# Looks of 512 columns for two groups at once in a recommendation tower

## The edit

- A look now serves one table for two groups: 16 matmuls of 512 columns. Pairs are groups (1, 2), (3, 4) and (5, 6); groups 0 and 7 keep looks of 256 columns, two tables to a unit.
- A match still has 2048 elements a partition, now 4 parts x 512 samples; each of the two match buffers holds half of a look's parts.
- All groups look up ten tables; the extra gathers and their transposes are gone.
- `turned` is one tensor for both groups of a pair, without pads; a gram has 27 rows instead of 32.
- For the splits ScalarE copies the raw table into PSUM as well, and VectorE subtracts from there. `raw_ps` has one place.
- The opening looks only at group 0 while tables are split.
- Within a pair: the looks come among the first group's turns, then its grams, then the second group's turns among layers; layers 2 and 3 of the pair's first group stand among the looks of the next pair. Layer 1 of both groups of a pair comes before the second group's grams.

The diff, cut to its core; in the lists of TensorE, ScalarE and SyncE, and in VectorE's, only the lines after the change are shown:

```diff
+def look_units(groups):
+    alone = LOOKS // 2
+    yield from ((0, 0, 2 * q) for q in range(alone))
+    for g in range(1, groups - 1, 2):
+        yield from ((g, g + 1, r) for r in range(LOOKS))
+    yield from ((groups - 1, groups - 1, 2 * q) for q in range(alone))
...
-        match = [sbuf(f"match{b}", [P, PARTS, N], fp32r) for b in range(2)]
-        look_ids = [sbuf(f"look_ids{b}", [P, 2, N], int16) for b in range(ID_SLOTS)]
+        match = [sbuf(f"match{b}", [P, PARTS * N], fp32r) for b in range(2)]
...
-        turned = [sbuf(f"turned{b}", [D, N * FEATURES + ROW - FEATURES]) for b in range(2)]
+        turned = sbuf("turned", [D, 2, N * FEATURES])
...
-        look_ps = [psum(f"look_ps{b}", [P, 2, N]) for b in range(2)]
+        look_ps = [psum(f"look_ps{b}", [P, 2 * N]) for b in range(2)]
         mid_ps = [psum(f"mid_ps{b}", [P, BANK]) for b in range(3)]
-        layer_ps = [psum(f"layer_ps{b}", [P, 2, N]) for b in range(2)]
+        layer_ps = psum("layer_ps", [P, 2, 2, N])
         row_number_ps = psum("row_number_ps", [P, PARTS])
+        raw_ps = layer_ps[0:table_rows].rearrange("p h o n -> p (h o n)")
...
+        IN_GROUP = TURNS + STEPS
         def turn_number(g, k):
-            return mid_place["turn", g, k]
+            return IN_GROUP * g + (k if k < TURNS - 1 else TURNS + 1)
         def gram_number(g, k):
-            return mid_place["gram", g, k]
-        def extra_number(g):
-            return mid_place["extra", g, 0]
+            return IN_GROUP * g + (TURNS - 1 + k if k < 2 else TURNS + k)
...
-                after(sp, tables_split, r - RAWS + 1)
+                after(sp, raw_copied, r - RAWS + 1)
...
+            for r in range(ID_SLOTS):
+                load_look_ids(pair_unit(1, r))
             sp.dma_start(dense[:, N:], dense_t[:, N:]).then_inc(dense_rest_in, 16)
+            load_look_ids(pair_unit(1, 5))
+            repack(0)
+            load_look_ids(pair_unit(1, 6))
             sp.dma_start(w1_dense_sum[:], w1_dense[:, 0, :]).then_inc(w1_dense_in, 16)
             sp.dma_start(w1_dense_second, w1_dense[:, 1, :]).then_inc(w1_dense_in, 16)
+            load_look_ids(pair_unit(1, 7))
             sp.dma_start(w1_pairs_sb[0:CHUNK_ROWS], w1_pairs).then_inc(weights_in, 16)
+            load_look_ids(pair_unit(1, 8))
             sp.dma_start(b1_sb[:], b1).then_inc(weights_in, 16)
             sp.dma_start(w2_sb[:], w2).then_inc(weights_in, 16)
             sp.dma_start(b2_sb[:], b2).then_inc(weights_in, 16)
             sp.dma_start(w3_sb[:], w3).then_inc(weights_in, 16)
+            load_look_ids(pair_unit(1, 9))
+            for g in range(1, last, 2):
+                if g > 1:
+                    repack(g - 1)
                     store_y(g - 2)
+                    for r in range(ID_SLOTS, LOOKS):
+                        load_look_ids(pair_unit(g, r))
+                for r in range(ID_SLOTS):
+                    load_look_ids(next_unit(g, r))
+                repack(g)
+                store_y(g - 1)
+            repack(last - 1)
+            store_y(last - 2)
+            store_y(last - 1)
+            repack(last)
+            store_y(last)
...
-                g = j // TILES
-                if j % TILES == 0 and g in EXTRA:
-                    if j == 0:
-                        pool.wait_ge(index_in, 16)
-                    after(pool, extra_turned, EXTRA.index(g))
-                    for t in range(TILES):
-                        pool.indirect_dma_start(
-                            out=extra[:, t, :], out_offset=None, in_=tables[LOOKED[LOOKS - 1]],
-                            in_offset=bass.IndirectOffsetOnAxis(ap=index[:, j + t, COLUMNS - 1:COLUMNS], axis=0),
-                        ).then_inc(extra_in, 16)
...
-            def look(g, r):
-                number, pair = look_number(g, r), pair_number(g, r // 2)
-                if g == 0 or r == LOOKS - 1:
-                    pe.wait_ge(tables_split, r + 1)
-                after(pe, looked, pair - 1)
-                pe.wait_ge(match_ready, number + 1)
-                for c in range(PARTS):
-                    for part in (table_high, table_low):
-                        last = nc.tensor.matmul(look_ps[pair % 2][:, r % 2, :], part[0:table_rows, r, c, :],
-                                                match[number % 2][0:table_rows, c, :],
-                                                start=(c == 0 and part is table_high),
-                                                stop=(c == PARTS - 1 and part is table_low))
-                last.then_inc(look_done, 1)
+            def look(u):
+                one, two, r = units[u]
+                for i in range(2):
+                    if one == 0 and two == 0:
+                        pe.wait_ge(tables_split, r + i + 1)
+                    if i == 0:
+                        after(pe, looked, u - 1)
+                    pe.wait_ge(match_ready, 2 * u + i + 1)
+                    if one == two:
+                        found = match[i][0:table_rows].rearrange("p (c n) -> p c n", n=N)
+                        for c in range(PARTS):
+                            for part in (table_high, table_low):
+                                end = nc.tensor.matmul(look_ps[u % 2][:, i * N:(i + 1) * N], part[0:table_rows, r + i, c, :],
+                                                       found[:, c, :], start=(c == 0 and part is table_high),
+                                                       stop=(c == PARTS - 1 and part is table_low))
+                    else:
+                        found = match[i][0:table_rows].rearrange("p (c n) -> p c n", n=2 * N)
+                        for c in range(HALF):
+                            for part in (table_high, table_low):
+                                end = nc.tensor.matmul(look_ps[u % 2][:], part[0:table_rows, r, i * HALF + c, :],
+                                                       found[:, c, :], start=(i == 0 and c == 0 and part is table_high),
+                                                       stop=(i == 1 and c == HALF - 1 and part is table_low))
+                    end.then_inc(match_used, 1)
...
-                    pe.wait_ge(looked, pair_number(g, LOOK_PAIRS - 1) + 1)
+                    pe.wait_ge(mid_out, turn_number(g, UNITS - 1) + 1)
+                    pe.wait_ge(looked, units_until(g))
                     pe.wait_ge(dense_put, g + 1)
-                if k == STEPS // TILES and g + 1 == groups:
+                if k == STEPS // TILES:
                     pe.wait_ge(mid_out, turn_number(g, TURNS - 1) + 1)
...
+                        sample = turned[:, g % 2, n:n + FEATURES]
+                        end = nc.tensor.matmul(
+                            mid_ps[number % 3][s * ROW:s * ROW + FEATURES, i * FEATURES:(i + 1) * FEATURES],
+                            sample, sample, start=True, stop=True)
+                end.then_inc(gram_done, 1)
...
             pe.wait_ge(identity_made, 1)
+            look(0)
+            turn(0, 0)
+            look(1)
+            turn(0, 1)
+            turn(0, 2)
+            look(2)
+            turn(0, 3)
+            look(3)
+            turn(0, 4)
             turn(0, 5)
+            look(4)
             turn(0, 6)
+            pe.wait_ge(dense_in, 16)
+            gram(0, 0)
+            gram(0, 1)
+            look(pair_unit(1, 0))
             turn(0, 7)
+            gram(0, 2)
+            gram(0, 3)
+            look(pair_unit(1, 1))
+            for g in range(1, last, 2):
+                look(pair_unit(g, 2))
+                turn(g, 0)
+                if g > 1:
+                    layer2(g - 2)
+                look(pair_unit(g, 3))
+                turn(g, 1)
+                if g > 1:
+                    layer3(g - 2)
+                for r in range(4, 9):
+                    look(pair_unit(g, r))
+                    turn(g, r - 2)
+                look(pair_unit(g, 9))
+                gram_steps(g)
+                if g == 1:
                     pe.wait_ge(dense_rest_in, 16)
                     pe.wait_ge(weights_summed, 1)
                     pe.wait_ge(weights_in, WEIGHT_DMAS)
+                layer1(g - 1, 0)
+                turn(g + 1, 0)
+                layer1(g - 1, 1)
+                turn(g + 1, 1)
+                look(next_unit(g, 0))
+                layer2(g - 1)
+                turn(g + 1, 2)
+                turn(g + 1, 3)
+                layer3(g - 1)
+                layer1(g, 0)
+                turn(g + 1, 4)
+                layer1(g, 1)
+                turn(g + 1, 5)
+                look(next_unit(g, 1))
+                turn(g + 1, 6)
+                gram_steps(g + 1)
+            layer2(last - 2)
+            turn(last, 0)
+            look(alone_unit(last, 2))
+            layer3(last - 2)
+            turn(last, 1)
+            look(alone_unit(last, 3))
+            turn(last, 2)
+            look(alone_unit(last, 4))
+            turn(last, 3)
+            layer1(last - 1, 0)
+            turn(last, 4)
```

(199 more changed lines are left out.)

311 lines of the change are left out of this document (63 added, 248 removed).

## The program it belongs to

```python
e = jnp.stack([tbl_0[ids[:, 0]], ..., tbl_25[ids[:, 25]]], axis=1)         # 2048 x 26 x 128
combined = jnp.concatenate([dense[:, None, :], e], axis=1)                 # 2048 x 27 x 128
interactions = jnp.einsum('bnd,bmd->bnm', combined, combined)
z = jnp.concatenate([dense, interactions[:, _TRIU_I, _TRIU_J]], axis=1)    # 351 products a sample
h = jnp.concatenate([z, dense], axis=1)                                    # 2048 x 607
h = jnp.maximum(h @ W_top1 + b_top1, 0.0)                                  # 607 x 512
h = jnp.maximum(h @ W_top2 + b_top2, 0.0)                                  # 512 x 256
y = h @ W_top3                                                             # 256 x 1
```

## Baseline

| | before |
|---|---|
| device time, median of 3 | 383.45 us (383.42 to 385.15) |
| profiled execution: time | 384.17 us |
| profiled execution: span | 382.2 us |
| TensorE matmul busy | 335.4 us (88%), 6088 instructions |
| VectorE busy | 184.2 us (48%) |
| ScalarE busy | 124.8 us (33%) |
| GpSimd busy | 259.7 us (68%) |
| TensorE look matmuls | 2 x 608 |
| VectorE matches | 76, 2286 ns each |
| GpSimd gathers into `rows` | 256, 970 ns each |
| mean granted TensorE clock | 0.973 |

### Its profile

One profiled execution on the slowest core, in us unless ns is written; L12 is line 12 of the kernel. 1 busy time (PEld: TensorE's weight loads), 2 busy tenths in 40 slices (PEclk: granted clock), 3 DMA queues, 4 the chain that ended last, 5 costly groups with the idle time before them and its releaser, 6 DMA issues.

```text
span 382.2 us, 13200 instructions
## 1 busy us (share of the span) xinstructions
PE 335.4 (88%) x6088; PEld 301.5 (79%) x6088; DVE 184.2 (48%) x90; ACT 124.8 (33%) x215; POOL 259.7 (68%) x275
## 2 busy tenths in 40 slices
PE   0788867686799899999799999999999999999995
PEld 0778757676788789889788898889888898888774
DVE  3899990337442297227532497227824396200000
ACT  2343441242223341334233341324222343324211
POOL 4877877777777777777777777777777777760200
PEclk9999995799899999999899999999999999999999
DMA  7766536944422445126421445125432533250400
GB/s 203 174 166 175 147 80 163 283 153 121 117 73 57 156 114 138 51 58 203 132 73 50 157 122 130 57 57 196 109 101 56 190 82 82 92 175 22 161 17 0
DMA packets 31460, 44.86 MB, mean 117 GB/s; under 512 B 17843, under 2 KB 23219, under 8 KB 31406
## 3 DMA queue, kind: packets, MB, share of 16 engines
q1 hardware_dynamic: 22038, 26.32, 22.9%
q0 software_dynamic: 8576, 17.44, 17.2%
q10 hardware_dynamic: 792, 0.26, 0.4%
HBM read 33.50 MB, written 10.49 MB: 115 GB/s over the span
## 4 chain that ended last, share of the span: by engine, by line
PE 56%; POOL 28%; issue 10%; DMA 3%; DVE 2%; ACT 1%; ACTq 0%; DVEq 0%
POOL rows L324 27%; PE look_ps L354 20%; PE mid_ps L392 10%; PE layer_ps L410 10%; PE layer_ps L419 7%; PE mid_ps L366 5%; PE layer_ps L407 3%; DVE match L523 2%; POOL extra L335 2%; DMA rows<-in_table,index 1%; DMA index<-in_index 1%; PE layer_ps L427 1%; ACT hidden L602 0%; ACT hidden L596 0%; ACTq L216 0%
## 5 line engine op out<-in xcount | busy, mean ns | idle before, releaser
L324 POOL DMA_INDIRECT rows<-in_table,index x256 | 248.2, 970 | 81.8 <-issue 75.0
L523 DVE TENSOR_TENSOR match<-look_ids,row_number_ps 125x2048 fp32r<-125x2048 int16 x76 | 172.6, 2286 | 141.5 <-PE look_ps L354 135.4
L354 PE MATMUL look_ps<-match,table_high 125*128 125x256 f32 x608 | 159.9, 299 | 19.3 <-DVE table_low L531 17.5
L354 PE MATMUL look_ps<-match,table_low 125*128 125x256 f32 x608 | 153.7, 289 | 0.0
L354 PEld LDWEIGHTS look_ps<-match,table_high 125*128 125x128 f32 x608 | 120.7, 198 | 24.0 <-issue 14.3
L354 PEld LDWEIGHTS look_ps<-match,table_low 125*128 125x128 f32 x608 | 120.8, 199 | 0.2 <-issue 0.2
L392 PEld LDWEIGHTS mid_ps<-turned 128*32 128x32 f32 x4096 | 46.3, 111 | 18.1 <-issue 14.5
L392 PE MATMUL mid_ps<-turned 128*32 128x27 f32 x4096 | 55.5, 197 | 4.9 <-ACT turned L580 1.5
L366 PE MATMUL mid_ps<-identity,rows 128*128 128x128 f32 x256 | 42.1, 289 | 16.6 <-DMA rows<-in_table,index 14.0
L565 ACT COPY turned<-look_ps 128x512 f32<-128x512 f32 (+1 forms) x40 | 31.8, 795 | 71.7 <-PE look_ps L354 71.7
L576 ACT COPY turned<-mid_ps 128x512 f32<-128x512 f32 x64 | 42.7, 673 | 26.2 <-PE mid_ps L366 25.8
(11 more groups left out here) (25 smaller groups left out, 52.1 us busy)
## 6 DMA issues: line engine op xcount, KB each, us to landing
scratch<-grams SPq DMA_DIRECT2D x8, 864.0 KB, 3.8
look_ids<-in_look_rows SPq DMA_DIRECT2D x40, 128.0 KB
rows<-in_table,index POOLq DMA_INDIRECT x256
scratch<-grams SPq DMA_DIRECT2D x8, 416.0 KB, 5.1
pairs<-scratch SPq DMA_DIRECT2D x88, 29.2 KB
grams<-in_table SPq DMA_DIRECT2D x4, 448.0 KB
pairs<-in_table SPq DMA_DIRECT2D x3, 448.0 KB
hidden<-in_table SPq DMA_DIRECT2D x3, 448.0 KB
```

Of the source, the lines that this page charges most:

```text
L324: pool.indirect_dma_start(out=rows[j % 2][:, at, :], out_offset=None, in_=tables[GATHERED[at]], in_offset=bass.IndirectOffsetOnAxis(ap=ind ...
L354: last = nc.tensor.matmul(look_ps[pair % 2][:, r % 2, :], part[0:table_rows, r, c, :], match[number % 2][0:table_rows, c, :], start=(c == ...
L523: nc.vector.tensor_tensor(match[number % 2][0:table_rows], look_ids[b][0:table_rows, r % 2].unsqueeze(1).broadcast_to(shape), row_number_p ...
```

## On the chip

The kernel now needs 14.5% more time.

| | before | after |
|---|---|---|
| device time, median of 4 | 383.44 us (382.82 to 385.15) | 443.38 us (436.71 to 444.95) |
| ratio | | 1.145 (95% interval 1.132 to 1.158) |
| span of the profiled execution | 382.2 us | 434.9 us |
| TensorE matmul busy | 335.4 us (88%) | 347.5 us (80%) |
| PE matmuls and transposes | 6088 | 5664 |

The kernel became 14.5% slower.

The account below looks back on a forecast made before the run. Three engines press together, the middle TensorE-bound, so the gain is at the ends. First pair done near 138 us, two more to 309, last group to 346, tail about 26: span 372, device time 373 us, range 363 to 383.

Parts of the forecast that it names:

- TensorE's work hardly changes; it is fed earlier: Whole kernel: wide matmuls save about 6 us, four more looks add 7.6, dropped transposes save about 1.5; gathers come sooner.
- 85.5 us: Middle of the kernel: estimated time for each pair of groups, no better than two groups before.
- to the end of group 0's grams: Opening: splits stand behind one group's looks alone, so group 0's grams finish near 53 us.
- last group's looks, turns and grams: After the three pairs: these, with group 6's layers, take 37 us, from 309 to 346 us.
- behind the last gram: Kernel's end: from last gram piece to span's end, 28.8 us before, about 26 with no other layer work between.
- the middle of the old kernel bound by TensorE: Old kernel, 220 to 260 us: TensorE busy 39.23 of 40 us at full granted clock, so TensorE-bound.
- The splits out of PSUM leave GpSimd alone: Table splits: VectorE reading PSUM should no longer stretch GpSimd's gathers; about nine stretches of roughly 0.75 us, 7 us, removed.
- the 17 us: GpSimd's gather stream could end 17 us earlier: eight extra gathers, 10 us, and about nine stretches, 7 us, removed.
- The third look of a pair waits for ScalarE: Pair's looks: third waits until ScalarE, behind the last gram piece, empties the first look's bank, about 1.4 us.
- the 12 ns for each of 480, 6 us: Looks: matmuls take 119 ns against 107 for their columns; if 12 ns are per instruction, 480 wide ones save about 6 us.
- The other side as I named it: VectorE holds up 30 wide looks; late ids and halved clock add 5 to 6 us a pair; about 390 us; slower 0.07.

## Review

### Why the prediction was wrong

I forecast 373 us, 3% faster, and the kernel took about 440 us, 14.5% slower.

**The main cause.** The change put the four gram steps of a group in a run, with one turn of 8 short instructions among them, where looks and layer work had stood between. A gram step is 64 float32 products, 128 matmuls and 128 weight loads, done in 1.8 us. TensorE's instructions arrive in batches of 256, and inside a run a new batch comes only every 3.5 us: in the grams of group 3 the packets that load them started at 206.47, 210.17 and 213.77 us, and work resumed at 208.87, 212.52 and 215.98. So TensorE stood still inside every run, with nothing that it waited for but its own instructions: the idle that the profile calls issue ahead of gram matmuls went from 0.9 to 31.8 us, of which 27.3 are such gaps, 21 of them, and 4.5 stand in front of a run, where TensorE waits for ScalarE's last copy. Behind several of these idles the granted clock fell to its lower level: it was 0.50 from 260 to 264 us, right behind the grams of group 4, and the mean fell from 0.973 to 0.933, which is 58 us at the lower level instead of 21. Work that had no part in the grams then ran slower: a wide look, 3.65 us of matmuls, took 6.19 us at 260.19. Over the whole span, which grew by 52.7 us, TensorE's idle grew by 40.6 us (46.8 to 87.4) and its busy time by 12.1, with 424 matmuls fewer. Three measurements show the cause. Putting only the gram steps of the old kernel in a run cost 37 us (383.9 to 420.8). Leaving out half of the gram matmuls, at most 29 us of work, took 52 us from the new kernel (to 388.2) and nothing from the old one (383.8), so that 57 us of distance became 4.4. Spreading the steps again, with layer 1 kept in time, gave back 22 us of the 57 (to 418.0), with gaps still left where two steps met. A first spreading, which put a look and half of layer 1 ahead of the last gram step, gained nothing (440.1): the gaps shrank to 13.4 us, but layer 1 waited longer for the dot products to come back through DRAM.

The Trainium skill says in "Runtime: NRT & Kernel Launch", Instruction fetch mechanics, that instructions are refilled in blocks of 16 KiB, 256 instructions, while the current ones run, and that crossing into the next block is mostly hidden. The trace agrees with the block: 44 packets of 16.4 KB for 11,328 instructions. It is hidden here only where other work stands between the gram steps; in a run the measurement decides, and it cost 0.2 to 2.2 us a block, in 12 of 21 cases 1.4 or more. In "TensorE: Matmul & The Clock Gate", Part 1, the skill says that idleness throttles the array's clock and activity releases it; the 0.50 behind the grams agrees.

**The step that failed: "TensorE's work hardly changes; it is fed earlier".** That sentence held two groups to 85.5 us, no more than before, and put the new order of the gram steps at nothing. At 1.8 us a step and 0.4 us a turn, the two runs of a pair would take 15.3 us. In the pair of groups 3 and 4 they took 24.5, from 204.4 to 216.4 and from 246.0 to 258.5. In the kernel before, no gram step is followed at once by another; a turn, a look or part of a layer always stands behind it, so its 1.8 us held only in that company. I read the duration and not the neighbours. Stage by stage, from the ends of the grams of groups 0, 2, 4, 6 and 7:

| stage | forecast, us | in the trace of the kernel after, us |
|---|---|---|
| to the end of group 0's grams | 53 | 60.6 |
| pair of groups 1, 2 | 85.5 | 97.2 |
| pair of groups 3, 4 | 85.5 | 100.7 |
| pair of groups 5, 6 | 85.5 | 104.4 |
| last group's looks, turns and grams | 37 | 42.9 |
| behind the last gram | 26 | 29.1 |

Idle of missing instructions is 21.1 of the 45.8 us by which the three pairs are too long, and 1.5 of the 7.6 us of the first stage. The rest of the pairs is not divided: the lower clock, VectorE's matches and late ids (12.3 us of VectorE's waits in all) have parts in it. The first stage's chain shows a gathered tile that took 7.7 us to land and then VectorE's matches and splits until 43.3 us. Behind the last gram the work ran as forecast, layer 1 starting 10.8 us later instead of 13.3 (in the old kernel it started at 366.77 us, not at 367.40 as the forecast read), and the lower clock, which fell in the last run of grams and lasted from 405.0 to 422.1 us, took that back.

A second reading failed with it. The forecast called the middle of the old kernel bound by TensorE, as it was busy 98% there; half of its gram matmuls left out, 27 us of busy time less, gave no time at all, since its turns then waited 39.7 us for gathers instead of 14.0.

**What held.** The splits out of PSUM leave GpSimd alone: beside a split a gather takes 0.94 us instead of up to 1.99. But the 17 us that this and the eight dropped gathers free (GpSimd was busy with gathers for 242.1 us instead of 256.5) were never used, since the turns came late: GpSimd waited 46.4 us for TensorE to free `rows`, against 2.7 us before. The third look of a pair waits for ScalarE, 1.68 us at 260.19 where the forecast had 1.4: 1.08 us of copy stands on the chain at 158.36 and 259.07, and the copy of a wide look takes 1198 ns against 789. A wide matmul starts 229 ns behind the last (14 steps from 52.11 to 55.32 us) and a narrow one before 121 ns (14 steps from 199.97 to 201.66), so the 12 ns for each of 480, 6 us, were sized rightly.

**The other side as I named it** was VectorE pacing the wide looks, late loads of the looks' ids and a halved clock in the gaps, about 390 us. Its parts are real but second: with the grams spread, early ids gave 7 us (418.0 to 411.0) and matches of half the length 12 us more (to 398.8). In the kernel after itself neither gave anything (440.8 and 440.2 us). There the idle by issue before grams had grown instead (35.4 and 38.8 us against 31.8) and the granted clock was lower (0.895 and 0.899 against 0.933 in the profiled executions); that these took what the edits gave fits, but was not isolated. With all three edits the kernel was still 15 us slower than the one before, its steps still meeting in places; what the rest is was not measured. Nor was the division of the loss between the late instructions and the lower clock behind them; both hang on the runs of gram steps, as the half grams show.

### What to carry to other kernels

Before short instructions are moved next to each other, count instructions, not only time: where 256 of them run in less time than the next 256 take to arrive (here 1.8 us against 3.5), long instructions must stand between, and a duration read from a kernel holds only beside the neighbours that it had there. In these traces, idle put down to "issue" that came back every 256 instructions was this, and it cost twice where the clock fell behind it. An edit that gives nothing while such gaps are there can be worth 7 or 12 us once they are closed, so take the largest wait away first and measure the small ones again.

### What the runs showed of the hardware that was not expected

- Batches of 256 TensorE instructions came every 3.4 to 3.7 us inside the new kernel's runs of gram steps, with DMA engines at a quarter of their load (share 0.25 from 200 to 260 us) and alike at 398 to 405 us, when the gathers had ended and GpSimd was idle (share 0.02). So contention with the gathers does not explain this pace. It can be longer where the DMA engines are full, as far as one place shows: in the old kernel with its gram steps in a run, batches at 62 to 77 us came 7.3 to 7.8 us apart, with 5.73 and 5.30 us of idle, while the DMA share was 0.91 to 1.03 up to 74 us.
- The same gram step takes 1.3 or 1.8 us: in the new kernel with its steps spread, 128 matmuls with their weight loads took 1.27 us behind half of layer 1 (at 209.77 us), and in the old one 1.83 us at 205.33 and 1.26 at its end (352.17). What sets which of the two it is was not tested.
- With gram matmuls of 28.2 us instead of 55.5, the old kernel, 88% busy on TensorE, gained no time at all (383.8 against 383.7 us).
